# Changing loads, constants, V's weight split and the order of the first stage in a transformer block

## The diff under test

- The first input chunk is loaded in two transfers (weights and the first 256 tokens, then the other tokens); for this the weights come before the tokens in a chunk. The last chunk is loaded whole, but split in the same two pieces.
- Position, class token and bias come in one transfer of 39 rows in place of four transfers; `onehot` picks and adds them. GpSimd makes a pattern of 64 x 37, VectorE repeats it over the images. The split of these rows moves from GpSimd to ScalarE and VectorE.
- V's lower weights are made on GpSimd, between the tiles' powers, no longer on VectorE.
- Tile 0 is normalised by VectorE directly from PSUM; its transposes stand before the last tile's embedding.
- The V passes of tiles 0 and 1 are reordered: those with the upper weights first. The banks are emptied in an order that fits.
- The two sums of magnitudes follow the last `xn_lo`; `TOTAL` moves from the middle of the first projection into the V products of tile 3; the keys of pair 0 come before the threshold.
- One warm-up matmul of eight is left out.

The core of the diff:

```diff
+def emptied(at):
+
+    return {1: 3, 2: 2}.get(at, at + 1)
+
...
+FIRST = SEQ + 2
...
 EARLY = 4
-
-WARM = 8
+PIECE = DIM + 256
+
+WARM = 7
...
-            for k in range(KP):
+            sp.dma_start(xw_sb[:, 0, 0:PIECE], xw[0][:, 0:PIECE]).then_inc(ld_xw[KP], 16)
+            sp.dma_start(xw_sb[:, 0, PIECE:], xw[0][:, PIECE:]).then_inc(ld_xw[0], 16)
+            sp.dma_start(first_sb[:, :], first_rows).then_inc(ld_small, 16)
+            for k in range(1, KP):
                 sp.dma_start(xw_sb[:, k, :], xw[k]).then_inc(ld_xw[k], 16)
-                if k == 2:
-                    sp.dma_start(pos_sb[0:KEYS, :], pos[0:KEYS, :]).then_inc(ld_small, 16)
-                    sp.dma_start(pos_sb[KEYS:SEQ, :], pos[KEYS:SEQ, :]).then_inc(ld_small, 16)
-                    sp.dma_start(first_sb[0:1, :], cls).then_inc(ld_small, 16)
-                    sp.dma_start(first_sb[1:SEQ, :], tok_bias.broadcast_to([SEQ - 1, DIM])).then_inc(ld_small, 16)
             for k in range(KD):
                 sp.dma_start(wv_sb[:, k, :], wv[:, k, :]).then_inc(ld_wv[k], 16)
...
-            pool.memset(onehot[:, :].bitcast(F32), 0.0).then_inc(filled, 1)
+            pool.memset(rows_of[:, :], 0.0).then_inc(filled, 1)
             pool.memset(first[:, :].bitcast(F32), 0.0).then_inc(filled, 1)
...
-            pool.affine_select(out=onehot[:, :], in_=onehot[:, :].bitcast(F32), compare_op=ALU.not_equal, fill=1.0, base=0,
-                               pattern=[[0, IMAGES], [-1, SEQ]], channel_multiplier=1).then_inc(onehot_hi, 1)
-            pool.wait_ge(onehot_hi, 1)
-            pool.affine_select(out=onehot[:, :], in_=onehot[:, :].bitcast(F32), compare_op=ALU.not_equal, fill=1.0, base=-64,
-                               pattern=[[0, IMAGES], [-1, SEQ]], channel_multiplier=1).then_inc(consts_ready, 1)
+
+            def row_pattern(n, base, step, row, fill):
+                if n:
+                    pool.wait_ge(rows_of_ready, n)
+                pool.affine_select(out=rows_of[:, :], in_=rows_of[:, :], compare_op=ALU.not_equal, fill=fill, base=base,
+                                   pattern=[[step, SEQ]], channel_multiplier=row).then_inc(rows_of_ready, 1)
+
+            row_pattern(0, 0, -1, 1, 1.0)
+            row_pattern(1, -SEQ, 128, 1, 1.0)
+            row_pattern(2, -(SEQ + 1), 0, 1, 1.0)
+            row_pattern(3, -(SEQ + 1), 128, 1, 0.0)
             pool.affine_select(out=ident[:, :], in_=ident[:, :], compare_op=ALU.not_equal, fill=1.0, base=0,
                                pattern=[[-1, 128]], channel_multiplier=1).then_inc(consts_ready, 1)
             pool.affine_select(out=mask[0:64, :], in_=mask[0:64, :], compare_op=ALU.is_ge, fill=HIDDEN_KEY, base=0,
                                pattern=[[-1, SEQ]], channel_multiplier=1).then_inc(consts_ready, 1)
 
-            pool.wait_ge(ld_small, 64)
-            pool.tensor_tensor(first_sb[:, :], first_sb[:, :], pos_sb[:, :], ALU.add).then_inc(add_ready, 1)
-            pool.wait_ge(add_ready, 1)
-            pool.tensor_copy(first[0:SEQ, :], first_sb[:, :]).then_inc(fh_done, 1)
-            pool.wait_ge(fh_done, 1)
-            pool.tensor_tensor(first[64:ROWS, :], first_sb[:, :], first[0:SEQ, :].bitcast(F32),
-                               ALU.subtract).then_inc(first_ready, 1)
+            def values_weights_lo(half, k):
+                c = slice(half * 512, half * 512 + 512)
+                pool.wait_ge(wvh_done, k + 1)
+                pool.tensor_tensor(wv_lo[:, k, c], wv_sb[:, k, c], wv_hi[:, k, c].bitcast(F32),
+                                   ALU.subtract).then_inc(wv_ready, 1)
 
             def inverse_root(i, rs):
                 pool.wait_ge(ve_ready, i + 1)
@@ -307,8 +318,15 @@
                 n = TILES[t][1]
                 pool.tensor_tensor(rs[0:n, t:t + 1], ve[0:n, t:t + 1], power[0:n, :], ALU.pow).then_inc(pow_done, 1)
 
-            for i in range(NT):
-                inverse_root(i, rs0)
+            inverse_root(0, rs0)
+            inverse_root(1, rs0)
+            values_weights_lo(0, 0)
+            inverse_root(2, rs0)
+            values_weights_lo(0, 1)
+            values_weights_lo(1, 0)
+            values_weights_lo(1, 1)
+            inverse_root(3, rs0)
+            inverse_root(4, rs0)
...
-            pool.wait_ge(shift_ready, NT)
+            pool.wait_ge(shift_ready, NT - 1)
...
-                pool.wait_ge(xn_done, i + 1)
+                if i:
+                    pool.wait_ge(xn_done, i)
...
-                act.wait_ge(shift_ready, i + 1)
+                act.wait_ge(shift_ready, i)
...
-                act.wait_ge(v_done, at + 1)
+                act.wait_ge(v_done, emptied(at))
...
-            for k in range(KP):
-                act.wait_ge(ld_xw[k], 16)
-                act.activation(xw_hi[:, k, :], xw_sb[:, k, :], ACT.Copy).then_inc(xwh_done, 1)
+            def inputs_hi(k, queue, a, b):
+                act.wait_ge(ld_xw[queue], 16)
+                act.activation(xw_hi[:, k, a:b], xw_sb[:, k, a:b], ACT.Copy).then_inc(xwh_done, 1)
+
+            inputs_hi(0, KP, 0, PIECE)
+            inputs_hi(0, 0, PIECE, XWC)
+            inputs_hi(1, 1, 0, XWC)
+            act.wait_ge(ld_small, 16)
+            act.wait_ge(filled, 5)
+            act.activation(first[0:FIRST, :], first_sb[:, :], ACT.Copy).then_inc(fh_done, 1)
+            for k in range(2, KP - 1):
+                inputs_hi(k, k, 0, XWC)
+            inputs_hi(KP - 1, KP - 1, 0, PIECE)
+            inputs_hi(KP - 1, KP - 1, PIECE, XWC)
             for k in range(KD):
                 act.wait_ge(ld_wv[k], 16)
                 act.activation(wv_hi[:, k, :], wv_sb[:, k, :], ACT.Copy).then_inc(wvh_done, 1)
             embedded(0)
             embedded(1)
-            normalised0(0)
+            transposed_hi(act, 0)
             embedded(2)
-            transposed_hi(act, 0)
             normalised0(1)
             normalised0(2)
+            transposed_hi(act, 1)
             embedded(3)
-            transposed_hi(act, 1)
-            values_out(0)
             transposed_hi(act, 2)
             embedded(4)
+            values_out(0)
+            normalised0(3)
+            values_out(2)
+            normalised0(4)
             values_out(1)
-            normalised0(3)
-            normalised0(4)
-            values_out(2)
             transposed_hi(act, 3)
             values_out(3)
             transposed_hi(act, 4)
...
         def _(dve):
             dve.memset(ones[:, :], 1.0).then_inc(ones_ready, 1)
 
-            for k in range(KP):
-                dve.wait_ge(xwh_done, k + 1)
-                dve.tensor_tensor(xw_lo[:, k, :], xw_sb[:, k, :], xw_hi[:, k, :].bitcast(F32),
+            dve.wait_ge(rows_of_ready, 4)
+            for part in range(2):
+                dve.tensor_copy(onehot[64 * part:64 * part + 64, :].rearrange("p (m s) -> p m s", m=IMAGES),
+                                rows_of[:, :].unsqueeze(1).broadcast_to([64, IMAGES, SEQ])).then_inc(onehot_ready, 1)
+
+            def inputs_lo(k, his, a, b):
+                dve.wait_ge(xwh_done, his)
+                dve.tensor_tensor(xw_lo[:, k, a:b], xw_sb[:, k, a:b], xw_hi[:, k, a:b].bitcast(F32),
                                   ALU.subtract).then_inc(xw_ready, 1)
 
-            def values_weights_lo(half, k):
-                c = slice(half * 512, half * 512 + 512)
-                dve.wait_ge(wvh_done, k + 1)
-                dve.tensor_tensor(wv_lo[:, k, c], wv_sb[:, k, c], wv_hi[:, k, c].bitcast(F32),
-                                  ALU.subtract).then_inc(wv_ready, 1)
+            inputs_lo(0, 1, 0, DIM)
+            inputs_lo(0, 2, DIM, XWC)
+            inputs_lo(1, 3, 0, XWC)
+            dve.wait_ge(fh_done, 1)
+            dve.tensor_tensor(first[64:64 + FIRST, :], first_sb[:, :], first[0:FIRST, :].bitcast(F32),
+                              ALU.subtract).then_inc(first_ready, 1)
+            for k in range(2, KP - 1):
+                inputs_lo(k, k + 2, 0, XWC)
+            inputs_lo(KP - 1, KP + 1, 0, PIECE)
+            inputs_lo(KP - 1, KP + 2, PIECE, XWC)
...
-                if i < NT:
+                if i == 0:
+                    dve.wait_ge(h_ready, 1)
+                    dve.tensor_scalar(xn[0:n, t, :], B[0][0:n, 0:DIM], mv[0:n, t, 0:1], w,
+                                      ALU.subtract, ALU.mult).then_inc(xn_first, 1)
+                elif i < NT:
                     dve.tensor_scalar(shift[0:n, t:t + 1], mv[0:n, t, 0:1], w, -1.0,
                                       ALU.mult, ALU.mult).then_inc(shift_ready, 1)
...
-            values_weights_lo(0, 0)
             together(variance0(0))
             together(variance0(1))
             together(refine0(0))
             together(variance0(2))
-            values_weights_lo(0, 1)
             transposed_lo(0)
             together(refine0(1))
             together(refine0(2))
             together(variance0(3))
-            values_weights_lo(1, 0)
-            values_weights_lo(1, 1)
```

(172 more changed lines are left out.)

## The computation

```python
proj = einsum('bnd,ed->bne', patches, W) + b            # 768 -> 256
h = concatenate([cls, proj], axis=1) + pos_embed
x = layernorm(h)                                        # no scale or shift
q, k, v = (einsum('ihm,bpm->bpih', W, x) + b for each of Q, K, V)
p = softmax(where(tril, q @ k / 8, -1e5))
h = h + einsum('idh,bqih->bqd', W_O, p @ v) + b_O
quantize(W) = clip(round(W / (mean(abs(W)) + 1e-5)), -1, 1)
h = h + relu(layernorm(h) @ quantize(W1).T + b1) @ quantize(W2).T + b2
```

## Baseline

| What | Value |
|---|---|
| Time, median of 3 runs | 126.02 us (125.83 to 126.04) |
| The profiled execution, its own time | 125.92 us |
| Its span in the profile | 123.8 us |
| PE (matmul) busy | 115.2 us, 93% |
| PEld (weight load) busy | 106.2 us, 86% |
| VectorE (DVE) busy | 85.8 us, 69% |
| ScalarE (ACT) busy | 63.6 us, 51% |
| GpSimd (POOL) busy | 69.3 us, 56% |
| Chain that ended last, by engine | PE 63%, DVE 16%, DMA 7%, SPq 5%, ACT 4% |

### Profiler output for the unedited kernel

One profiled execution on the slowest core, in us unless ns is written; L12 is line 12 of the kernel. 1 busy time (PEld: TensorE's weight loads), 2 busy tenths in 40 slices (PEclk: granted clock), 3 DMA queues, 4 the chain that ended last, 5 costly groups with the idle time before them and its releaser, 6 DMA issues.

```text
span 123.8 us, 4214 instructions
## 1 busy us (share of the span) xinstructions
PE 115.2 (93%) x1737; PEld 106.2 (86%) x1737; DVE 85.8 (69%) x207; ACT 63.6 (51%) x139; POOL 69.3 (56%) x96
## 2 busy tenths in 40 slices
PE   6999969996999989999999999999999988999981
PEld 6898967784977878999999999999999987999970
DVE  0459889998699896787777777686037997016462
ACT  4558747572232616384747566454220248868630
POOL 7346142299305956799999999544003139697000
PEclk9999999999999999999999999999999999999999
DMA  4999999963434561000000000000000000000023
GB/s 137 302 384 405 417 421 447 405 198 74 107 90 107 127 152 25 5 0 5 5 0 5 5 0 5 5 0 5 0 8 0 0 5 0 0 0 0 5 85 111
DMA packets 4002, 12.55 MB, mean 101 GB/s; under 512 B 935, under 2 KB 1601, under 8 KB 3472
## 3 DMA queue, kind: packets, MB, share of 16 engines
q1 hardware_dynamic: 3888, 12.03, 28.3%
q10 hardware_dynamic: 96, 0.26, 0.9%
HBM read 9.25 MB, written 0.61 MB: 80 GB/s over the span
## 4 chain that ended last, share of the span: by engine, by line
PE 63%; DVE 16%; DMA 7%; SPq 5%; ACT 4%; issue 2%; POOL 1%; DVEq 0%
PE bank L876 17%; PE bank L955 10%; PE bank L934 7%; PE bank L1013 7%; PE bank L999 6%; SPq L242 5%; PE bank L816 5%; DMA xw_sb<-in_xw 5%; DVE xw_lo L544 4%; PE bank L904 4%; DVE absum L610 4%; PE bank L918 3%; PE bank L784 3%; DMA Vc<-Vt 2%; DVE xn_lo L598 2%
## 5 line engine op out<-in xcount | busy, mean ns | idle before, releaser
L876 PE MATMUL bank<-xn_hi,wqk_hi 128*128 128x296 f32 x64 | 20.5, 321 | 1.4 <-DVE xn_lo L598 1.2
L308 POOL TENSOR_TENSOR rs<-ve,power 128x1 f32<-128x1 f32 (+1 forms) x10 | 6.6, 659 | 22.7 <-DVE ve L564 22.7
L876 PE MATMUL bank<-xn_lo,wqk_hi 128*128 128x296 f32 x64 | 19.2, 300 | 0.0
L876 PE MATMUL bank<-xn_hi,wqk_lo 128*128 128x296 f32 x64 | 19.1, 298 | 0.0
L342 POOL TENSOR_TENSOR SM<-SM,top 128x296 f32<-128x296 f32 x16 | 11.6, 746 | 11.8 <-DVE top L696 11.3
L816 PE MATMUL bank<-wv_split,xn_hi 128*128 128x512 f32 (+1 forms) x40 | 13.9, 407 | 0.9 <-DVE xn_lo L598 0.9
L459 ACT ACTIVATE qk<-bank,cols 128x296 f32<-128x296 f32 x16 | 8.1, 507 | 12.1 <-PE bank L876 12.1
L876 PEld LDWEIGHTS bank<-xn_hi,wqk_hi 128*128 128x128 f32 x64 | 12.0, 188 | 2.5 <-DVE xn_lo L598 1.6
L465 ACT ACTIVATE z_hi<-bank,cols 128x296 fp32r<-128x296 f32 x16 | 7.3, 506 | 9.8 <-PE bank L934 9.8
L876 PEld LDWEIGHTS bank<-xn_lo,wqk_hi 128*128 128x128 f32 x64 | 12.1, 189 | 0.0
L876 PEld LDWEIGHTS bank<-xn_hi,wqk_lo 128*128 128x128 f32 x64 | 12.0, 188 | 0.0
(11 more groups left out here) (90 smaller groups left out, 336.6 us busy)
## 6 DMA issues: line engine op xcount, KB each, us to landing
xw_sb<-in_xw SPq DMA_DIRECT2D x6, 424.0 KB, 5.3
w_sb<-in_w SPq DMA_DIRECT2D x2, 1024.0 KB, 11.3
wqk_sb<-in_wqk SPq DMA_DIRECT2D x1, 1536.0 KB, 15.7
Vc<-Vt SPq DMA_DIRECT2D x11, 128.0 KB
wv_sb<-in_wv SPq DMA_DIRECT2D x2, 512.0 KB, 7.2
wo_sb<-in_wo SPq DMA_DIRECT2D x1, 1024.0 KB, 18.5
wqk_sb<-in_wqk SPq DMA_DIRECT2D x1, 512.0 KB, 8.1
out<-late SPq DMA_DIRECT2D x4, 128.0 KB, 1.7
```

Source lines behind the costliest of these rows:

```text
L876: last = mm(J_BANK[half][:, 0:HALF], a[:, w], b[:, k, tok], start=(m == 0), stop=(m == len(terms) - 1))
```

## A guess before measuring

It took VectorE's chain to the first masked scores, then ScalarE's queries of pair 1, as the bound: about 0.5 us gained there, 0.9 us with small waits and a possibly earlier `xn_lo`, giving 125.1 us, range 123.6 to 126.2 us.

## On the chip

Slower: a run takes 1.4% more time than it did.

The changed kernel takes 127.5 us (median of 4 runs, 127.36 to 128.01) against 125.92 us of the kernel before in the same runs. The ratio is 1.0135, with a 95% interval of 1.0091 to 1.0179: slower by 1.7 us, 1.1 to 2.3 us. All ratios here leave out executions more than 1.5% above the fastest of the same kernel; in one experiment (the copies starting late) these are two of four.

The account below looks back on a forecast made before the run.

Parts of the forecast that it names:

- What TensorE waits for: Until the second head pair's projection TensorE waits for VectorE, ScalarE and GpSimd; later it is nearly always busy.
- Embedding of tile 0 1.0 us earlier, by faster input splits: Front: without GpSimd's `first` work beside VectorE's last four input splits, last chunk split, tile 0 comes 1.0 us earlier.
- GpSimd's price of 1.30 us for a lower-weight split: V's four lower-weight splits, moved to GpSimd, each cost 1.30 us, like a subtraction of that size.
- Last `xn_lo` at 26 us: End of normalisation: the last `xn_lo` ends at 26 us instead of 29.48, with both weight sums behind it.
- 10.55 us from there to the masking of the first scores: VectorE after the last `xn_lo`: 7.55 - 1.40 idle + 4.4 for two sums, so masking starts at 36.55 us, not 37.03.
- The strongest way to slower: GpSimd's splits, slowed by VectorE, hold back tiles 3 and 4 by 1.5 us; masking 38 us, kernel 127.0; slower 0.16.
- Tail: After the second head pair's projection TensorE is nearly always busy, so an earlier start there should last to the end.

## Looking back

### Why the prediction was wrong

Forecast were 125.1 us and a faster kernel; measured were 127.5 us and a ratio of 1.0135 (1.0091 to 1.0179). The main cause is the row of copies that lays V out for attention: of all that the first attention product needs it is ready last, and the change starts it 1.81 us later. The sync engine issues 35 of these copies without a gap, some 0.7 us each, and cannot start before both halves of tile 0's V are emptied. In the kernel before the row ran from 23.64 to 47.55 us and the last copy landed at 49.28 us, just ahead of the first attention product at 49.32 us. The change puts the upper-weight passes of both halves first and finishes the second half behind passes of tile 1; so that half is emptied third, the row starts at 25.45 us, and the product at 51.94 us after a wait of 1.92 us, 0.97 us of which one unusually long copy added in this execution.

Behind this row hides a second term of about the same size, the later masking: with both weight sums before it VectorE masks the first scores at 38.03 us in place of 37.03 us, and the queries of pair 1, which follow it, come 0.84 us later. With four copies moved from the sync engine to ScalarE the changed kernel came to 1.0075 (1.0043 to 1.0106) of the time before, and with the old order of the V passes to 1.0078 (1.0045 to 1.0111): about half of the loss is gone. With the two weight sums put back to their old place alone it was no faster than with the whole change, 1.0185 (1.0128 to 1.0243). With the sums put back and the four copies moved it came to 1.0011 (0.9968 to 1.0055). The kernel before with only the start of the row delayed, by one wait, came to 1.0138 (1.0037 to 1.0240); part of that may be TensorE's clock, since the one execution of four without a fall of the granted clock took 127.03 us, 1.1 us above the median before.

The Trainium skill (Perfetto Trace Analysis, section "What 'DMA-bound' means") counts among such limits the sequencer of the issuing engine, whose track is then solid with DMA slices. This trace agrees: from 25.45 to 50.30 us the issues stand 0.04 us apart, while the DMA engines were 47% busy in that stretch.

Point by point:

- **What TensorE waits for (the step that failed).** The prediction said that until the second head pair's projection TensorE's waits come from VectorE, ScalarE and GpSimd, and that it is nearly always busy later. It followed those three engines alone; the copies on the sync engine had no term in the sum, and no reason was given. The wait that they cause stands right behind that projection: 1.92 us in the changed kernel. The profile before named them: SPq with 5% of the chain, at the line of the V copies, and `Vc<-Vt` behind it. Copies that land 0.04 us before their reader starts have no slack, and the reordering touched exactly what releases them.
- **Embedding of tile 0 1.0 us earlier, by faster input splits.** Wrong: its statistics start at 14.21 us, before the change at 14.05 us. The splits did get faster without GpSimd beside them, 1.02 us for 848 columns in place of 1.23 us on average. But TensorE took over as the limit: from 8.39 us it ran embedding matmuls in a row until tile 0 was done. It started late because the second input chunk arrived late. ScalarE's row for it, before and in the changed kernel (start us, us, what, idle before):

```profile
5.04 0.91 ACT L429 ACTIVATE xw_hi<-xw_sb 128x848 fp32r<-128x848 f32 x1 [0.37 <-DMA xw_sb<-in_xw]
...
6.35 0.91 ACT L448 ACTIVATE xw_hi<-xw_sb 128x848 fp32r<-128x848 f32 x1 [1.89 <-DMA xw_sb<-in_xw]
```

  It starts at 6.35 us in place of 5.04 us. The chunk is issued fourth, at 2.20 us, behind both pieces of the first chunk and the constant rows; before, it was issued second, at 1.19 us. This is read from the traces; no run tried it.
- **GpSimd's price of 1.30 us for a lower-weight split.** Right: 1.26 us.
- **Last `xn_lo` at 26 us.** It ended at 27.60 us. About 1.2 us of the difference is, by estimate, the missing lead of the embedding (14.21 us, where 14.05 less 1.0 was counted on).
- **10.55 us from there to the masking of the first scores.** Right: 38.03 - 27.60 = 10.43 us. But with `xn_lo` 1.6 us late, moving the sums behind it made the masking 1.0 us later and the queries of pair 1 0.84 us later, where 0.5 us earlier was forecast. This is the second step that failed: `xn_lo` was put at 26 us and came at 27.60 us.
- **The strongest way to slower.** The prediction had the masking at 38 us and 127.0 us, by GpSimd's splits slowed and holding back tiles 3 and 4. The masking came at 38.03 us, but that agreement is luck: GpSimd was not slowed, and from 21.64 us the chain to the last `xn_lo` runs through TensorE's V passes and holds no step of GpSimd. Nor did the masking set the end: with the two sums put back alone the queries came 1.64 us earlier, the wait for the copies grew to 2.46 us, and the kernel took 1.0185 of the time before.
- **Tail.** Right that it keeps what it is given: from the first attention product to the end 74.5 us before and 74.4 us after.

### What to carry to other kernels

Before a reordering is priced, list every engine that the moved work releases, transfer-issuing queues too, and read in the chain of waits how closely each ends ahead of its reader. A row of many small transfers is work of the issuing engine: its start plus its count times the time of one issue is a term like any other, and whatever delays its first transfer delays its last, as long as it runs without a gap. When one chain has been shortened, look for the next: here putting right the copies alone or the masking alone did not bring the time back, and both together did. Reordering that starts a consumer earlier (here the first projection, by 1.36 us) gains nothing while another chain with the same end has no slack.

### What the runs showed of the hardware

- Issuing a copy within SBUF of 1 to 32 rows of 4 KB took the sync engine 0.51 to 0.83 us, median 0.65 us in the kernel before; one took 1.64 us in the changed kernel, unexplained. Issued by ScalarE, the six copies of the changed kernel with four copies moved had a median of 0.77 us, and one took 1.59 us. The Trainium skill (DMA: Bandwidth & Descriptors, section "Issuing engines are not separate DMA queues") says that issuing from several engines saves only the time that the sequencer takes to start a transfer, usually small beside the transfer. Here, too, one issue is the smaller part: the last copy needs 2.25 us from the start of its issue until it has landed, and 0.67 us of that is the issue. But the issues follow one another, so for 35 small copies they add up to 24 to 25 us, and that was the limit; four copies on the other queue took the ratio from 1.0135 to 1.0075.
- After a TensorE wait of 2.26 us in one execution (four copies moved), and 1.88 us in another (copies of the kernel before starting late), the granted clock went to half (1.2 GHz); in the first it read 0.50 from 44 to 46 us, in the second from 52 to 55 us. In the profiled execution of the changed kernel a wait of 2.27 us was followed by full clock, and so were waits of 2.46 us (sums put back) and 2.27 us (old order of the V passes). So a new wait of this size can cost more than its length, in some executions: in the first, the 12 projection passes behind the wait took 2.34 us, and 1.82 us at full clock.
- VectorE's split of 848 columns took 1.03 to 1.04 us while GpSimd was idle, in both kernels. In the kernel before, the three splits beside GpSimd's work on `first` (7.98 to 11.37 us) took 1.30, 1.22 and 1.57 us.
